# Two steps of a mixture-of-experts layer in one block, its router a step ahead, and another place for the masked column of a hosted Householder reduction

## Chip, cores and metric

The kernel runs on one core of a Trainium2 chip. The time is that of the whole program on the device, in microseconds (us). TensorE (PE) multiplies matrices, VectorE (DVE) and ScalarE (ACT) work elementwise, GpSimd (POOL) takes powers, SyncE (SP) clears semaphores.

## What is computed

Four layers of a graph network with feed-forward parts on x of 32 x 256 rows with 128 features. The change touches the feed-forward part of layer 2, a dense mixture of eight experts with two chosen for each row, and the reduction of a graph Laplacian to tridiagonal form, which layer 3 needs for its eigenvectors and which runs hosted inside that part.

```python
def _L2_ffn_ref(x, Wg, bg, W1, b1, W2, b2):
    xf = x.reshape(-1, D)
    gate_logits = xf @ Wg + bg
    top_w, top_i = jax.lax.top_k(gate_logits, 2)
    top_w = jax.nn.softmax(top_w, axis=-1)
    w_dense = jnp.sum(jax.nn.one_hot(top_i, E) * top_w[..., None], axis=1)
    out = jnp.zeros_like(xf)
    for e in range(E):
        h = jax.nn.gelu(xf @ W1[e] + b1[e], approximate=False)
        out = out + w_dense[:, e:e + 1] * (h @ W2[e] + b2[e])
...
x = x + _L2_ffn_ref(_layernorm(x, axis=-1), ...)
...
_, U = jnp.linalg.eigh(L_norm)
```

## The kernel before

`moe` goes over 16 steps of 512 rows. Each step is one block of five instruction queues, ended by a barrier; the loop body holds two steps and is run four times for the first eight steps and four times for the last eight. Within a block every queue's order is written out by hand, and semaphores join the queues.

A step begins with normalised rows, turned (`xnT`). The router comes first: TensorE multiplies by `wg` (L2066), VectorE adds the bias, takes the two largest logits of eight and their places (L2182 to L2197), ScalarE takes a tanh of their gap, VectorE forms the dense weights `wd` (L2204 to L2215), TensorE turns them (L2092), ScalarE copies, TensorE multiplies them by `b2` (L2099), and VectorE adds the rows to that in `acc` (L2220). Then it takes the statistics of the next step's rows (L174, L177). For each expert e there are four `up` products with 512 columns (L2074), four gelus on ScalarE, sixteen `down` products (L2079) and an addition of the weighted result on VectorE (L2230); the up products of e + 1 run ahead of the down products of e. At the end the sum is copied into x (L2249), and the barrier follows.

The class `Reduction` is hosted in between: 16 Householder reflections a step, numbered n, 256 in all, each a chain that the next one needs.

- `tensor_dots` (L2993): the masked column x, in `xe`, times itself and its first element.
- `vector_v` (L3040 to L3068): the norm (a power on POOL), v in `vb`, scalars in `sc`, and the second half of the last update of the matrix A (L3123).
- `tensor_rows`: v spread over all partitions (L3003), v times A as a row (L3008), and, after ScalarE copied the spread v into `vrow` (L3022), A times v as a column (L3014).
- `vector_w` (L3082 to L3111 and L3099): v times the row, w, the next masked column (L3108) and the first half of the update; `scalar_rows` scales the row on ScalarE (L3024) for the row of w.

Reflection 0 of a step lies in the head. Then each expert hosts an odd one (2e + 1) among the up products of e + 1 and an even one (2e + 2) among its own down products. VectorE puts the addition of expert (n - 3) / 2 between v and w of the odd ones. In the first eight steps the column has two blocks of 128 rows, `tiles` is [0, 1]; in the last eight it has one, [1], so that its products, spreads and updates are half as many or half as wide.

## Time and profile before

| | us |
|---|---|
| median of 3 runs | 5820.2 |
| lowest, highest | 5812.35, 5824.6 |
| the profiled execution | 5827.95 |
| its span | 5826.1 |
| in it, layer 2 feed-forward | 1888.6 |
| in it, all VectorE, TensorE busy | 3912.2, 4259.3 |

The profile is of one execution. A row of the timeline has the start from the span's begin, the length, the engine, the line of the kernel, the operation with what it writes and reads, and the number of instructions merged in the row; in brackets stands how long the engine was idle before it and what it then waited for. The difference of two starts on one engine is what the work in between took with its waits.

### The profile page before, as it was taken

The numbers are of one execution on the slowest core, as the hardware profiler recorded it, in microseconds if no ns is written. First come the engines' busy times: TensorE is split into PE (matmuls) and PEld (weight loads), VectorE is DVE, ScalarE is ACT, GpSimd is POOL, SyncE is SP. The second block draws the span as 40 slices with busy tenths as digits, with TensorE's granted clock in tenths as the row PEclk, the third lists the DMA queues.
The fourth block names the chain that finished last, engine by engine and source line by source line (L and its number), as shares of the span: only waits on it lengthen the run. The fifth ranks groups of instructions, "written<-read, shape, count | busy, mean of one in ns | idle before, by whom it ended". The sixth has DMA issues, their size and how long they took to land. (4 is left out here: it accounts for less than half of the span.)

```text
span 5826.1 us, 86145 instructions
## 1 busy us (share of the span) xinstructions
PE 4259.3 (73%) x25938; PEld 3244.5 (56%) x25938; DVE 3912.2 (67%) x18572; ACT 1856.0 (32%) x4781; POOL 720.5 (12%) x955
## 2 busy tenths in 40 slices
PE   6958888875997899888888888888860010675775
PEld 5746666653665788766666675656540010454564
DVE  6946666633786445487878788878879999344223
ACT  4634444322664455422222223323320000121232
POOL 1001111010000000011111110001010000146332
PEclk9979999988998999899989999999985555898998
DMA  1010000000000000000000000000000000001456
GB/s 35 1 33 1 1 1 1 1 2 9 1 1 25 22 1 1 1 1 1 1 1 1 1 1 1 1 1 1 1 1 0 0 1 0 1 28 45 152 166 190
DMA packets 84826, 107.57 MB, mean 18 GB/s; under 512 B 13064, under 2 KB 64912, under 8 KB 84368
## 3 DMA queue, kind: packets, MB, share of 16 engines
q1 hardware_dynamic: 75152, 82.89, 4.8%
q0 software_dynamic: 9216, 19.19, 0.9%
q8 instruction: 211, 3.46, 0.2%
q14 instruction: 247, 2.02, 0.1%
HBM read 78.68 MB, written 23.37 MB: 18 GB/s over the span
## 5 line engine op out<-in xcount | busy, mean ns | idle before, releaser
L2074 PE MATMUL PS<-xnT,l2f_w 128*128 128x512 f32 x1024 | 553.0, 666 | 0.0
L2079 PE MATMUL PS<-l2f_w,l2f_hT 128*128 128x128 f32 x4096 | 541.8, 289 | 7.0 <-DVE l2f_acc L2230 7.0
L2148 ACT ACTIVATE l2f_hT<-PS,l2f_b 128x512 f32<-128x512 f32 x512 | 351.3, 686 | 576.3 <-PE PS L2074 555.3
L2079 PEld LDWEIGHTS PS<-l2f_w,l2f_hT 128*128 128x128 f32 x4096 | 502.6, 201 | 7.5 <-issue 7.5
L3029 POOL TENSOR_TENSOR hh_scalars<-hh_scalars,hh_half 128x1 f32<-128x1 f32 x256 | 169.5, 662 | 1473.3 <-DVE hh_scalars L3040 1473.3
L1782 PE MATMUL PS<-l2g_hT,l2g_wih 128*128 128x128 f32 (+3 forms) x1152 | 304.6, 416 | 11.7 <-DVE l2g_hT L1918 11.7
L2074 PEld LDWEIGHTS PS<-xnT,l2f_w 128*128 128x128 f32 x1024 | 190.1, 207 | 138.2 <-issue 138.2
L1782 PEld LDWEIGHTS PS<-l2g_hT,l2g_wih 128*128 128x128 f32 x1152 | 220.0, 198 | 62.4 <-DVE l2g_hT L1918 19.8
L1838 ACT ACTIVATE l2g_gates<-PS,l2g_bias 128x128 f32<-128x128 f32 (+3 forms) x576 | 202.1, 424 | 157.6 <-PE PS L1788 120.3
L3003 PEld LDWEIGHTS PS<-ident,hh_v 128*128 128x128 f32 x768 | 114.0, 201 | 215.3 <-DVE hh_v L3056 202.9
L3003 PE MATMUL PS<-ident,hh_v 128*128 128x128 f32 x768 | 150.8, 308 | 98.0 <-DVE hh_v L3056 97.1
L2762 ACT ACTIVATE l3f_hT<-PS,l3f_pk 128x256 f32<-128x256 f32 x284 | 117.4, 470 | 326.3 <-PE PS L2728 324.2
L3014 PEld LDWEIGHTS PS<-hh_v,hh_a 128*128 128x128 f32 x1280 | 180.8, 199 | 68.8 <-ACT hh_v_row L3022 60.4
L3022 ACT ACTIVATE hh_v_row<-PS 128x256 f32<-128x256 f32 (+1 forms) x256 | 84.0, 328 | 398.3 <-PE PS L3003 398.2
L2993 PEld LDWEIGHTS PS<-hh_xe 128*128 128x128 f32 x768 | 112.6, 200 | 169.9 <-issue 101.7
L3024 ACT ACTIVATE hh_p_row<-PS,hh_scalars 128x256 f32<-128x256 f32 (+1 forms) x256 | 107.6, 420 | 307.0 <-DVE hh_scalars L3086 307.0
L3014 PE MATMUL PS<-hh_v,hh_a 128*128 128x1 f32 x1280 | 177.5, 249 | 35.6 <-ACT hh_v_row L3022 25.8
L3739 PE MATMUL PS<-ident,eb_z 128*128 128x128 f32 x4 | 1.1, 427 | 264.8 <-PEq L3176 264.8
L3008 PE MATMUL PS<-hh_a,hh_v 128*128 128x256 f32 (+1 forms) x768 | 192.4, 362 | 0.0
L2993 PE MATMUL PS<-hh_xe 128*128 128x2 f32 x768 | 120.1, 249 | 88.0 <-issue 42.8
L2230 DVE SCALAR_TENSOR_TENSOR l2f_acc<-PS,l2f_wd,l2f_acc 128x128 f32<-128x128 f32 x512 | 144.2, 345 | 41.7 <-PE PS L2079 23.9
L2807 POOL DMA_INDIRECT routed_y<-l3f_y,l3f_slot x142 | 135.9, 957 | 253.2 <-DVE l3f_slot L2784 227.7
(689 smaller groups left out, 10790.0 us busy)
## 6 DMA issues: line engine op xcount, KB each, us to landing
l3f_pk<-L_ffn_pack_dram SPq DMA_DIRECT2D x71, 580.0 KB, 3.9
l3f_xs<-routed_rows SPq DMA_DIRECT2D x71, 132.0 KB, 2.2
l3f_yb<-routed_y SPq DMA_DIRECT2D x32, 256.0 KB, 4.4
l2f_w<-L_ffn_W_dram SPq DMA_DIRECT2D x16, 256.0 KB
out_dram<-x_resident SPq DMA_DIRECT2D x16, 256.0 KB, 4.4
l0f_inw<-L_ffn_hy_in_w_T_dram SPq DMA_DIRECT2D x1, 2336.0 KB, 8.4
routed_y<-l3f_y,l3f_slot POOLq DMA_INDIRECT x142, 3.5
routed_rows<-l3f_rows,l3f_at POOLq DMA_INDIRECT x128, 2.3
```

The lines of the kernel that those rows point to most:

```text
L1782: ins = nc.tensor.matmul(out(g), wih[:, p - 1, g, :], windows(src, p, t), start=(t == 0 or g % 2 == 0), stop=(t == 0))
L1838: nc.scalar.activation(gates[:, c, g, 0:size], PS[:, 3 * c + bank, at:at + size], ACT.Tanh if g == 2 else ACT.Sigmoid, bias=bias[:, 0, p - ...
L2074: nc.tensor.matmul(PS[:, 2 + k, :], w1[:, e, k * PT:(k + 1) * PT], core.xnT[:, :], start=True, stop=True).then_inc(s["h_psum"], 1)
L2079: last = nc.tensor.matmul(PS[:, e_bank(e), t * PT:(t + 1) * PT], hT[:, e % 2, k, t * PT:(t + 1) * PT], w2[:, e, k, :], start=(k == 0), sto ...
L2148: nc.scalar.activation(hT[:, e % 2, k, :], PS[:, 2 + k, :], ACT.Gelu, bias=b1[:, e, k:k + 1]).then_inc(s["gelu_done"], 1)
L2230: nc.vector.scalar_tensor_tensor(out=acc[:, t, :], in0=PS[:, e_bank(e), t * PT:(t + 1) * PT], scalar=wd[:, t, e:e + 1], in1=acc[:, t, :], ...
L2807: nc.gpsimd.indirect_dma_start(out=core.scratch.y[:, :], out_offset=bass.IndirectOffsetOnAxis(ap=slot[:, g, a:a + 1], axis=0), in_=y[:, g ...
L2993: last = nc.tensor.matmul(PS[:, self.small, N:N + 2], self.xe[:, t, 0:1].to_broadcast([PT, PT]), self.xe[:, t, :], start=(t == tiles[0]), ...
L3003: last = nc.tensor.matmul(PS[:, self.small, t * PT:(t + 1) * PT], self.vb[:, t:t + 1].to_broadcast([PT, PT]), self.core.ident[:, :], start ...
L3008: last = nc.tensor.matmul(PS[:, self.wide, c0:N], self.vb[:, t:t + 1].to_broadcast([PT, PT]), self.A[:, t, c0:N], start=(t == tiles[0]), s ...
L3014: last = nc.tensor.matmul(PS[:, self.small, N + 2 + t:N + 3 + t], self.A[:, j, t * PT:(t + 1) * PT], self.vb[:, j:j + 1], start=(j == tile ...
L3029: self.core.nc.gpsimd.tensor_tensor(self.sc[:, 2:3], self.sc[:, 0:1], self.half[:, :], ALU.pow)\
```

## The change

One block holds two steps (`M` = 2), 32 reflections and 16 experts in a row, of which the second eight use the other half of `xn`, `xnT`, `wd` and `acc`. So there are 8 blocks instead of 16, and the loop is run twice in each half. The router of a step is taken out of its head and spread over the step ahead of it: statistics behind v of reflection 0, standardised rows at 2, largest logits at 6, masks at 8, weights at 10, first sum at 14 on VectorE; the transposes, logits, turned weights and products with `b2` on TensorE ahead of the even dot products of experts 1, 2, 5 and 6. A block of its own, `first_gates`, does the first step's router.

In the reduction TensorE no longer spreads v. It spreads the masked column x directly behind the dot products, into the upper half of bank 7, once ScalarE has read the p row of the reflection before from that bank. ScalarE copies it, and VectorE adds the term by which v differs from x in one element (two additions at the end of `vector_v`, in place of a read in `vector_w`). `vrow` has two sets.

```diff
-def moe(core, tag, x, shared, red=None):
+def moe(core, tag, x, red):
+    M, R = 2, red.HH
+    ENDS = M * ALL
...
+        wd = core.sb(st, f"{tag}_wd", [PT, 2, G4, ALL])
+        acc = core.sb(st, f"{tag}_acc", [PT, 2, G4, D])
...
+        def norm_stats(dve, s, q, rows):
+            for t in range(G4):
+                nc.vector.bn_stats(core.bst[:, t, :], rows[:, t, :]).then_inc(s["stats_done"], 1)
+            for t in range(G4):
+                dve.wait_ge(s["stats_done"], G4 * q + t + 1)
+                nc.vector.bn_aggr(core.mv[:, t, :], core.bst[:, t, :]).then_inc(s["stats_ready"], 1)
...
+        def turn_rows(pe, s, q, to):
+            if q:
+                pe.wait_ge(s["acc_ready"], q)
+            for t in range(G4):
+                pe.wait_ge(s["xn_ready"], G4 * q + t + 1)
+                last = nc.tensor.transpose(PS[:, 0, t * PT:(t + 1) * PT], core.xn_all[:, to, t, :], core.ident[:, :])
+            last.then_inc(s["xnT_psum"], 1)
...
+        def gate_logits(pe, s, q, to):
+            pe.wait_ge(s["xnT_ready"], q + 1)
+            for t in range(G4):
+                last = nc.tensor.matmul(PS[:, 0, t * E:(t + 1) * E], core.xnT_all[:, to, t * PT:(t + 1) * PT],
+                                        wg[:, :], start=True, stop=True)
+            last.then_inc(s["lg_psum"], 1)
...
+        def largest(dve, s, q):
+            dve.wait_ge(s["lg_psum"], q + 1)
+            nc.vector.tensor_tensor(lg[:, :, :], PS[:, 0, 0:G4 * E].rearrange("p (t e) -> p t e", t=G4),
+                                    bg[:, :].unsqueeze(1).to_broadcast([PT, G4, E]), ALU.add)\
+                .then_inc(s["lg_ready"], 1)
+            dve.wait_ge(s["lg_ready"], q + 1)
+            for t in range(G4):
+                nc.vector.max(top[:, t, :], lg[:, t, :]).then_inc(s["top_done"], 1)
+            dve.wait_ge(s["top_done"], G4 * (q + 1))
+            nc.vector.tensor_tensor(gap[:, 0, :], top[:, :, 0], top[:, :, 1], ALU.subtract)\
+                .then_inc(s["gap_done"], 1)
+
...
+        def chosen(dve, s, q):
+            for t in range(G4):
+                nc.vector.max_index(idx[:, t, :], top[:, t, :], lg[:, t, :]).then_inc(s["idx_done"], 1)
+            dve.wait_ge(s["idx_done"], G4 * (q + 1))
+            nc.vector.tensor_copy(idxf[:, :, :], idx[:, :, 0:2]).then_inc(s["idxf_done"], 1)
+            dve.wait_ge(s["idxf_done"], q + 1)
...
+        def gates(dve, s, q, to):
+            dve.wait_ge(s["tanh_done"], q + 1)
+            nc.vector.tensor_scalar(wt[:, 0, :], gap[:, 1, :], 0.5, 0.5, ALU.mult, ALU.add).then_inc(s["w0_done"], 1)
...
+        def gates_by_expert(pe, s, q, to):
+            pe.wait_ge(s["wd_ready"], q + 1)
...
+        def sum_of_b2(pe, s, q):
+            pe.wait_ge(s["wT_ready"], q + 1)
...
+        def first_sum(dve, s, q, to, rows):
+            dve.wait_ge(s["b2_psum"], q + 1)
+            nc.vector.tensor_tensor(acc[:, to, :, :], rows, PS[:, 0, :].rearrange("p (t d) -> p t d", t=G4),
+                                    ALU.add).then_inc(s["acc_ready"], 1)
...
+        def first_gates(s):
+            with nc.Block() as block:
...
+                    gates_by_expert(pe, s, 0, 0)
+                    sum_of_b2(pe, s, 0)
+
...
+                def _(dve):
+                    largest(dve, s, 0)
+                    chosen(dve, s, 0)
+                    gates(dve, s, 0, 0)
+                    first_sum(dve, s, 0, 0, X[:, 0:G4, :])
+
+        def body(pair, s, other, tiles):
...
-                    if red:
-                        red.pool_root(pool, s, 0)
-                    ln_pool(core, pool, s)
-                    if red:
-                        for n in range(1, red.HH):
-                            red.pool_root(pool, s, n)
+                    for n in range(M * R):
+                        red.pool_root(pool, s, n)
+                        if n % R == 0:
+                            norm_root(pool, s, n // R)
...
-                    if red:
-
-                        gates_by_expert()
-                        sum_of_b2()
...
+                    for e in range(ENDS):
+                        q, to = e // ALL, (e // ALL + 1) % 2
+                        red.tensor_dots(pe, s, 2 * e + 1, tiles)
+                        if e + 1 < ENDS:
                             up(e + 1, range(0, 2))
-                        if red:
-                            red.tensor_rows(pe, s, 2 * e + 1, tiles)
-                        if ahead:
+                        red.tensor_rows(pe, s, 2 * e + 1, tiles)
+                        if e + 1 < ENDS:
                             up(e + 1, range(2, FK))
-                        if e == ALL - 2:
-                            pe.wait_ge(s["acc_ready"], 1)
-                            ln_tensor(core, pe, s)
+                        if e % ALL == 1:
+                            turn_rows(pe, s, q, to)
+                        if e % ALL == 2:
+                            gate_logits(pe, s, q, to)
+                        if e % ALL == 5:
+                            gates_by_expert(pe, s, q, to)
+                        if e % ALL == 6:
+                            sum_of_b2(pe, s, q)
                         pe.wait_ge(s["gelu_done"], FK * (e + 1))
-
-                        if red and e >= 1:
+                        if e >= 1:
                             pe.wait_ge(s["acc_step"], G4 * e)
-                        if not red and e >= 2:
-                            pe.wait_ge(s["acc_step"], G4 * (e - 1))
-                        if red and e + 1 < ALL:
+                        if e + 1 < ENDS:
                             red.tensor_dots(pe, s, 2 * e + 2, tiles)
                         down(e, 0)
                         down(e, 1)
-                        if red and e + 1 < ALL:
+                        if e + 1 < ENDS:
                             red.tensor_rows(pe, s, 2 * e + 2, tiles)
                         down(e, 2)
                         down(e, 3).then_inc(s["e_psum"], 1)
-                        if e == 0 and not red:
-                            sum_of_b2()
 
...
+                    red.scalar_x_row(act, s, 0, tiles)
                     gelus(0, range(0, 2))
...
+                    for e in range(ENDS):
+                        q, to = e // ALL, (e // ALL + 1) % 2
+                        red.scalar_x_row(act, s, 2 * e + 1, tiles)
+                        if e + 1 < ENDS:
+                            gelus(e + 1, range(0, 2))
+                        red.scalar_p_row(act, s, 2 * e + 1, tiles)
+                        if e + 1 < ENDS:
+                            gelus(e + 1, range(2, FK))
+                        if e % ALL == 1:
+                            turned_rows(act, s, q, to)
+                        if e % ALL == 3:
+                            half_gap(act, s, q)
+                        if e % ALL == 5:
+                            turned_gates(act, s, q)
+                        if e + 1 < ENDS:
+                            red.scalar_x_row(act, s, 2 * e + 2, tiles)
...
+                        if e % ALL == ALL - 1:
+                            dve.wait_ge(s["acc_step"], G4 * (e + 1))
+                            nc.vector.tensor_copy(rows_of(m), acc[:, m, :, :]).then_inc(s["x_done"], 1)
...
+                    for n in range(M * R):
+                        q, to, part = n // R, (n // R + 1) % 2, n % R
+                        reflect(n, red.vector_v)
+                        if n % 2 and n >= 3:
+                            add((n - 3) // 2)
+                        if part == 0:
+                            norm_stats(dve, s, q, rows_of(q + 1))
+                        if part == 2:
+                            norm_rows(dve, s, q, to, rows_of(q + 1))
+                        if part == 6:
+                            largest(dve, s, q)
+                        if part == 8:
+                            chosen(dve, s, q)
+                        if part == 10:
+                            gates(dve, s, q, to)
+                        if part == 14:
+                            first_sum(dve, s, q, to, rows_of(q + 1))
+                        reflect(n, red.vector_w)
+                    add(ENDS - 1)
...
+        first_gates(sets[1])
+        PAIRS = STEPS // M
+        steps(core, sets, PAIRS // 2, lambda p, s, other: body(p, s, other, [0, 1]))
+        steps(core, sets, PAIRS // 2, lambda p, s, other: body(p, s, other, [1]), PAIRS // 2)
...
+        if n:
+            pe.wait_ge(s["hh_p_row"], n)
+        for t in tiles:
+            last = nc.tensor.matmul(PS[:, self.wide, N + t * PT:N + (t + 1) * PT],
+                                    self.xe[:, t, 0:1].to_broadcast([PT, PT]), self.core.ident[:, :],
+                                    start=True, stop=True)
+        last.then_inc(s["hh_x_row"], 1)
...
         pe.wait_ge(s["hh_v_ready"], n + 1)
-        for t in tiles:
-            last = nc.tensor.matmul(PS[:, self.small, t * PT:(t + 1) * PT],
-                                    self.vb[:, t:t + 1].to_broadcast([PT, PT]), self.core.ident[:, :],
-                                    start=True, stop=True)
-        last.then_inc(s["hh_v_row"], 1)
+        pe.wait_ge(s["hh_v_kept"], n + 1)
         for t in tiles:
             last = nc.tensor.matmul(PS[:, self.wide, c0:N], self.vb[:, t:t + 1].to_broadcast([PT, PT]),
                                     self.A[:, t, c0:N], start=(t == tiles[0]), stop=(t == tiles[-1]))
...
-        pe.wait_ge(s["hh_v_kept"], n + 1)
...
+    def scalar_x_row(self, act, s, n, tiles):
 
         nc, PS, c0 = self.core.nc, self.core.PS, tiles[0] * PT
-        act.wait_ge(s["hh_v_row"], n + 1)
-        nc.scalar.activation(self.vrow[:, c0:N], PS[:, self.small, c0:N], ACT.Copy).then_inc(s["hh_v_kept"], 1)
+        act.wait_ge(s["hh_x_row"], n + 1)
+        nc.scalar.activation(self.vrow[:, n % 2, c0:N], PS[:, self.wide, N + c0:2 * N], ACT.Copy)\
+            .then_inc(s["hh_v_kept"], 1)
...
+        dve.wait_ge(s["hh_v_kept"], n + 1)
+        mark(v.tensor_scalar(self.vrow[:, n % 2, bass.ds(k + 1, 1)], sc[:, 1:2], sc[:, 6:7], None, ALU.add))
+        mark(v.tensor_scalar(sc[:, 11:12], sc[:, 1:2], sc[:, 6:7], None, ALU.add))
...
-        dve.wait_ge(s["hh_v_kept"], n + 1)
...
-        mark(v.tensor_scalar(sc[:, 11:12], vrow_k, 1.0, None, ALU.mult))
```

Here is how the rows stand in the queues. TensorE at the head of a step, before, from its first dot products; `hh_xe` is the masked column with its first element, `hh_v` is v, `l2f_w_144` the first weights of the experts, `l2f_w_145` the second.

```order
L2993 MATMUL PS<-hh_xe 128x2 x2
L2066 MATMUL PS<-l2f_wg,xnT 128x8 x4
L2074 MATMUL PS<-xnT,l2f_w_144 128x512 x2
L3003 MATMUL PS<-ident,hh_v 128x128 x2
L3008 MATMUL PS<-hh_a,hh_v 128x256 x2
L3014 MATMUL PS<-hh_v,hh_a 128x1 x4
L2074 MATMUL PS<-xnT,l2f_w_144 128x512 x2
L2092 MATMUL PS<-ident,l2f_wd 8x128 x4
L2099 MATMUL PS<-l2f_b_147,l2f_wT 128x128 x4
L2993 MATMUL PS<-hh_xe 128x2 x2
L2074 MATMUL PS<-xnT,l2f_w_144 128x512 x2
```

And now, at the head of a pair of steps:

```order
L3049 MATMUL PS<-hh_xe 128x2 x2
L3055 MATMUL PS<-ident,hh_xe 128x128 x2
L2190 MATMUL PS<-xnT,l2f_w_144 128x512 x2
L3067 MATMUL PS<-hh_a,hh_v 128x256 x2
L3072 MATMUL PS<-hh_v,hh_a 128x1 x4
L2190 MATMUL PS<-xnT,l2f_w_144 128x512 x2
L3049 MATMUL PS<-hh_xe 128x2 x2
L3055 MATMUL PS<-ident,hh_xe 128x128 x2
L2190 MATMUL PS<-xnT,l2f_w_144 128x512 x2
```

The router's products (L2066, L2092, L2099) are gone from between the dot products of reflections 0 and 1, and the spread (L3003, now L3055) stands behind the dots and reads `hh_xe` instead of standing ahead of the row product and reading `hh_v`.

VectorE at the end of v's part of reflection 2 of the first step, before, where the rows of the next step are standardised (`xn`):

```order
L3065 REGISTER_ALU
L3065 RECIPROCAL hh_tau<-hh_scalars 128x1
L3066 RECIPROCAL hh_scalars<-hh_scalars 128x1
L3068 TENSOR_SCALAR hh_scalars<-hh_scalars 128x1
L185 TENSOR_SCALAR xn<-x_resident,mean_var,rstd 128x128 x4
L3082 SCALAR_TENSOR_TENSOR hh_junk,hh_scalars<-hh_v_row,PS 128x256
L3084 REGISTER_ALU
L3084 TENSOR_SCALAR hh_scalars<-hh_v_row 128x1
```

And now at reflection 8, where the router's masks (`l2f_eq`) are made from the places of the largest logits:

```order
L3131 REGISTER_ALU
L3131 TENSOR_SCALAR hh_v_row<-hh_scalars 128x1
L3132 TENSOR_SCALAR hh_scalars<-hh_scalars 128x1
L3134 TENSOR_SCALAR hh_scalars<-hh_scalars 128x1
L2102 MAX_INDEX l2f_idx<-l2f_top,l2f_lg 128x8 x4
L2104 CAST l2f_idxf<-l2f_idx 128x8
L2107 TENSOR_TENSOR l2f_eq<-l2f_iota,l2f_idxf 128x32 x2
L3147 SCALAR_TENSOR_TENSOR hh_junk,hh_scalars<-hh_v_row,PS 128x256
```

The two additions (L3131, L3132) stand ahead of the last operation of v's part, the read L3084 behind the product with the row is gone, and a part of the router lies between v and w.

## Rows read from the trace of the kernel before

**Rows 1.** Busy time by stretch: the layer 2 feed-forward; the first row names the columns.

```profile
core 0: us, PE busy (x) PEld busy (x) DVE busy (x) ACT busy (x) POOL busy (x), PEclk, DMA share, GB/s
2443.33:4331.91 1888.58, 1621.41 (x9088) 1215.21 (x9088) 1541.87 (x9536) 555.72 (x1076) 189.61 (x288) 0.93 0.00 1
```

**Rows 2.** Timeline of DVE, the end copies of four steps (start us, us, engine, line).

```profile
3232.52 0.43 DVE L2249 COPY x_resident<-l2f_acc 128x512 f32 x1
...
3369.45 0.43 DVE L2249 COPY x_resident<-l2f_acc 128x512 f32 x1
...
3498.64 0.43 DVE L2249 COPY x_resident<-l2f_acc 128x512 f32 x1
...
3600.91 0.43 DVE L2249 COPY x_resident<-l2f_acc 128x512 f32 x1
```

**Rows 3.** Timeline of DVE, one expert with two blocks ([idle before <-releaser]).

```profile
3335.68 0.15 DVE L3040 TENSOR_SCALAR hh_scalars<-PS 128x1 f32<-128x1 f32 x1
...
3339.44 0.42 DVE L3082 SCALAR_TENSOR_TENSOR hh_junk<-hh_v_row,PS 128x256 f32<-128x256 f32 x1 [0.92 <-PE PS L3008]
...
3342.72 0.15 DVE L3040 TENSOR_SCALAR hh_scalars<-PS 128x1 f32<-128x1 f32 x1
...
3349.77 0.15 DVE L3040 TENSOR_SCALAR hh_scalars<-PS 128x1 f32<-128x1 f32 x1
```

**Rows 4.** Timeline of PE in the same stretch.

```profile
3337.72 0.71 PE L3003 MATMUL PS<-ident,hh_v 128*128 128x128 f32 x4 [0.53 <-DVE hh_v L3056]
3338.26 1.03 PE L3008 MATMUL PS<-hh_a,hh_v 128*128 128x256 f32 x4
```

**Rows 5.** Timeline of DVE, one expert with one block.

```profile
3574.84 0.16 DVE L3040 TENSOR_SCALAR hh_scalars<-PS 128x1 f32<-128x1 f32 x1
...
3575.45 0.21 DVE L3049 TENSOR_SCALAR hh_unit_half<-hh_xe,hh_scalars 128x1 f32<-128x1 f32 x1
...
3575.59 0.16 DVE L3050 TENSOR_TENSOR hh_a_masked<-hh_a,hh_after 128x1 f32 x1
...
3576.86 0.14 DVE L3066 RECIPROCAL hh_scalars<-hh_scalars 128x1 f32<-128x1 f32 x1
...
3577.04 0.15 DVE L3068 TENSOR_SCALAR hh_scalars<-hh_scalars 128x1 f32<-128x1 f32 x1
...
3579.87 0.16 DVE L3040 TENSOR_SCALAR hh_scalars<-PS 128x1 f32<-128x1 f32 x1
...
3585.69 0.16 DVE L3040 TENSOR_SCALAR hh_scalars<-PS 128x1 f32<-128x1 f32 x1
```

**Rows 6.** Timeline of PE, the seam between two steps with one block.

```profile
3590.24 0.28 PE L2993 MATMUL PS<-hh_xe 128*128 128x2 f32 x2
...
3601.66 0.35 PE L2993 MATMUL PS<-hh_xe 128*128 128x2 f32 x2 [2.01 <-PEq L2046]
...
3612.09 0.58 PE L2993 MATMUL PS<-hh_xe 128*128 128x2 f32 x2
...
3612.53 3.76 PE L2074 MATMUL PS<-xnT,l2f_w 128*128 128x512 f32 x4
...
3622.00 0.28 PE L2993 MATMUL PS<-hh_xe 128*128 128x2 f32 x2
```

**Rows 7.** Timeline of DVE, the router's work in that seam.

```profile
3604.44 0.19 DVE L2182 TENSOR_TENSOR l2f_lg<-PS,l2f_bg 128x32 f32<-128x32 f32 x1
...
3606.04 0.28 DVE L3082 SCALAR_TENSOR_TENSOR hh_junk<-hh_v_row,PS 128x128 f32<-128x128 f32 x1
...
3608.73 0.17 DVE L2204 TENSOR_SCALAR l2f_wt<-l2f_gap 128x4 f32<-128x4 f32 x1 [0.30 <-ACT l2f_gap L2156]
...
3609.34 0.19 DVE L2215 TENSOR_TENSOR l2f_wd<-l2f_eq 128x32 f32<-128x32 f32 x1
...
3612.39 0.69 DVE L2220 TENSOR_TENSOR l2f_acc<-x_resident,PS 128x512 f32<-128x512 f32 x1 [2.86 <-PE PS L2099]
...
3614.06 0.12 DVE L3040 TENSOR_SCALAR hh_scalars<-PS 128x1 f32<-128x1 f32 x1
```

**Rows 8.** Timeline of ACT, the p row of an odd reflection.

```profile
3583.80 0.37 ACT L3024 ACTIVATE hh_p_row<-PS,hh_scalars 128x128 f32<-128x128 f32 x1 [1.25 <-DVE hh_scalars L3086]
```

220 lines of the change are left out of this document (83 added, 137 removed).

## Prediction

> **What bounds the kernel now.** I read the busy table by stretches first. The layer 2 feed-forward runs from 2443.3 to 4331.9 us, 1888.6 of 5826.1 us, and the diff touches nothing outside it. VectorE is busy for 1542 us of it and TensorE for 1621, so neither is simply full [rows 1]. The end copies of the steps give the period: 129.2 us for a step that follows inside the loop body and 136.9 us for one that starts behind the loop's branch while both 128-row blocks of the matrix are live (first eight steps), and 102.3 us with one block (last eight) [rows 2]. A step holds 16 reflections, two for each expert, so I then looked at one expert of each half.
>
> Two blocks: VectorE takes the dot products (L3040) at 3335.68, 3342.72 and 3349.77. The second interval, 7.05 us, holds an expert's addition and is VectorE from end to end. The first, 7.04 us, has one hole of 0.92 us, in which VectorE waits for TensorE's L3008 [rows 3]. The cause stands on TensorE: L3008 can only start 0.54 us after L3003, the spread of v, which itself waits for v [rows 4].
>
> One block: 10.85 us for an expert, 5.03 and 5.82, VectorE with hardly a hole [rows 5].
>
> Sixteen intervals at these rates are 112.7 us (two blocks, 16 x 7.045) and 86.8 us (one, 8 x 10.85). The rest of a step, 16.5 and 15.5 us, is its seam: the tail in which the last down products and their addition stand alone, the branch and barrier, the router in a chain over four engines, and what follows from it. For one block its parts can be read off. Tail: from the last dot products to those of the next step 11.42 us, 6.0 over a normal 5.4. Head: the first interval is 10.43 us, 5.0 over. Behind it four up products stretch to 3.76 us, TensorE running at 1.2 GHz, the lower level of its granted clock, after it waited for the router, and that interval is 9.91 us, 4.1 over a normal odd one [rows 6]. These make 15.1 of the 15.5.
>
> **The change part by part.**
>
> *The seam, every second time.* Two steps share a block, so 8 seams of 16 are left, and these without the router. In the head, the router's VectorE work goes (below), and its waits for ScalarE and TensorE. What is left of the first interval for one block is a normal even one, 5.03 us [rows 5], and the statistics of the next rows, some 1.1 of the 1.67 us below: I take 6.2 us. So the seam keeps 6.0 + 0.8 = 6.8 us of 15.5 for one block. The low-clock interval goes, since what TensorE did before it was to stand and wait for the router. For two blocks I take off what one block loses (4.2 for the router, 4.1 for the clock): 16.5 - 8.3 = 8.2 us. The bound the other way is that the low level follows the tail's waits too: 4.1 us more each, 33 us over eight blocks.
>
> *The router inside the intervals.* Its instructions do not vanish; they stand now between v and w of the even reflections 0, 2, 6, 8, 10 and 14, on VectorE. From starts on VectorE: logits to both masks 1.60 us (L2182 to L3082), weights 0.61 + 0.19 = 0.80 us, first sum and statistics together 1.67 us: 4.1 us [rows 7]. The standardised rows stood at reflection 2 before and filled the hole there; I take them as long as it, 0.9 us. With two more semaphore waits where the chain is split, 5.2 us a step. One block has no hole: 5.0 us, after 0.2 us for small gaps. Two blocks: the hole of 0.92 us becomes 0.16 us (below) plus some 0.14 us behind it, so about 0.3 is free at each of six places: 5.2 - 1.8 = 3.4 us. Neither end is far: nothing hidden gives 5.2, the old hole gives 5.2 - 5 x 0.9 = 0.7. On TensorE the transposes, logits and bias products go behind the up products of the odd intervals, where VectorE ends last by about a microsecond; I cost them at nothing, and if that cover were gone they would be some 3 us a step.
>
> *The spread behind the dots.* The masked column x goes through TensorE directly behind the dot products, ScalarE copies it, and VectorE adds the one element in which v differs. For TensorE this is the same L3003 pair at another time. Two blocks, even interval: the rows product can start when v is there, so VectorE's L3082 comes 0.54 us earlier [rows 3, 4], and 7.04 becomes 6.50. TensorE keeps the same products and loses its wait for v, 0.53 us in the row of L3003: 7.04 - 0.53 = 6.51, as full as VectorE. What VectorE pays: two additions with a pointer as scalar, one narrow read less. A pointer operation starts its successor 0.14 us later (L3049 to L3050). They stand between L3066 and L3068, which are 0.18 us apart already for a wait, and push L3068 to 0.08 + 0.14 + 0.14 = 0.36: +0.18, minus 0.07 for the read that goes, is +0.11 us [rows 5]. The ends are 0 and 0.28. In two blocks it falls into the hole in even intervals and counts in odd ones: 7.05 + 0.11 = 7.16, so 13.65 us an expert instead of 14.09. With one block it counts in the odd interval and is about paid in the even one by ScalarE's copy not being waited for: 10.8 us.
>
> The Trainium skill (VectorE: DVE Perf Modes, section on the TRN2 errata) gives an instruction from SBUF 58 cycles plus its elements, at 0.96 GHz 0.06 us for one element. By it the two additions would hide nearly whole in the wait that is there, and the change would be -0.05 us instead of +0.11; over 192 intervals that is 31 us less in the sum. The rows show 0.14 us for an operation of this kind, so I keep the row.
>
> *New waits.* The spread of x waits for ScalarE to have read the previous p row, since both lie in one bank of PSUM. Queued behind it on TensorE are up or down products, so all would wait. ScalarE reads that row from 3583.80 for 0.37 us, and the next dot products are read by VectorE at 3585.69, so the product itself issued at about 3585.3: 1.1 us to spare [rows 5, 8]. Nothing. VectorE's wait for the copied column lies some 2 us behind the dots, the copy about 1 us behind them: nothing. The first block of its own ahead of the loop runs the router once as a chain: about the old head, 10.4 us [rows 6], between 6 and 15.
>
> *Sum.* Two blocks, a pair of steps: 16 x 13.65 = 218.4, router 2 x 3.4 = 6.8, seam 8.2, the copy of the first step's rows, now in the middle, 0.5: 233.9. Four pairs 935.6, one loop edge at 136.9 - 129.2 = 7.7: 943.3 us. One block: 16 x 10.8 = 172.8, router 10.0, seam 6.8, copy 0.5: 190.1; four are 760.4, and a loop edge for which I take 4, between 0 and 7.7: 764.4. With 10.4 in front: 1718.1 us against 1888.6, a gain of 170.5. The profiled execution took 5827.95 us (span 5826.1), 7.75 over the median 5820.2. 5827.95 - 170.5 - 7.75 = 5649.7; I say **5649 us**.
>
> **The rivals.**
>
> *The clock stays low at block starts.* For it: the tail and the barrier, where TensorE also waits, are kept. Against: the low interval stands behind the router's waits, not behind the tail. 4.1 x 8 = 33 us: 5682. The Trainium skill (TensorE: Matmul & The Clock Gate, HAM oscillation) has it that a stretch of idleness puts the array back to the slow clock; by that rule the tail alone can do it, and the time would be this rival's.
>
> *The spread is not the wait it looks like.* TensorE has nothing left in the two-block even interval, 6.51 us against 6.50. If it becomes the bound or the chain is held elsewhere, the 0.54 us come back and VectorE's 0.11 are lost everywhere: 64 x 0.45 = 29 us for the half, up to 0.17 more on 128 intervals: 5678 to 5700. The gain from the seams stays.
>
> *Slower than before.* TensorE stands at the new wait for the p row. On ScalarE that read is queued behind two gelus in odd intervals; if they come later because TensorE's products do, each delays the other. To eat 170 us it needs 0.67 us for each of 256 reflections, so ScalarE must be late by 1.1 + 0.67 = 1.8 us. It now ends 1.1 us early [rows 8], and the gelus are where they were. At 2.2 us late the time is 5649 + 256 x 1.1, 5930.
>
> *More than forecast.* The additions hide whole and the router fills more: 31 + 15 us, 5603.
>
> **How the numbers follow.** Forecast as it stands, within 5615 to 5675: 0.60. Clock: 0.12. Spread: 0.15. More than forecast: 0.08. Slower: 0.03, no change 0.02 (a gain lost to a mixture of these). The range 5603 to 5705 leaves out about 0.2 of this. A measurement here tells 0.2% from nothing, about 12 us; all cases but the last two are faster by more: 0.95, 0.02, 0.03.
>
> **What would show it.** In the profile after: end copies of a pair about 234 and 190 us apart; 32 reflections between two seams; the VectorE dots of two-block experts 13.65 us apart, with a hole below 0.2 us ahead of the product with the rows; of one-block experts 10.8; the two additions 0.14 us each; no four up products of 3.76 us in the second interval of a block; no wait of TensorE for the p row. Wrong would be the steps on prices if the even interval stayed at 7.0 us, on seams if the first and last interval of a block were together more than 8 us over two normal ones, and the whole if TensorE waited for ScalarE at the spread.

## The result and the profile after

The changed kernel takes 5652.38 us (median of 4 runs, 5647.01 to 5656.87) against 5821.17 us before on the same chip (5812.35 to 5824.6). The ratio is 0.9712, 95% interval 0.9695 to 0.9729: 169 us, 2.9%, are gone. The forecast was 5649 us, with a range of 5603 to 5705. The profiled execution has a span of 5654.2 us (5656.01 us in all), the one of before 5826.1 us.

The first view is the busy table by stretches, over the whole feed-forward from the first router product to the end of the last copy, and then over the halves with two blocks and with one, counted from the first VectorE read of the dot products (columns as in [rows 1]).

```profile
core 0: us, PE busy (x) PEld busy (x) DVE busy (x) ACT busy (x) POOL busy (x), PEclk, DMA share, GB/s
2451.20:4161.80 1710.60, 1519.76 (x9108) 1166.68 (x9108) 1565.12 (x9815) 547.43 (x1078) 194.57 (x289) 0.97 0.00 1
...
2461.75:3399.36 937.61, 881.46 (x5311) 687.70 (x5312) 863.61 (x5024) 291.39 (x540) 114.84 (x144) 0.98 0.00 1
3399.36:4161.30 761.94, 632.36 (x3774) 474.05 (x3773) 698.43 (x4768) 254.13 (x536) 79.67 (x144) 0.98 0.00 1
```

Against [rows 1] the stage is 178 us shorter, while VectorE is busy 23 us longer, with two additions more and one read less in each reflection. What went is waiting. VectorE is now busy for 92% of both halves, where it was 82% of the stage, and TensorE's mean granted clock rose from 0.93 to 0.97.

Timeline of VectorE, the end copies (they answer [rows 2]), from the half with two blocks and the half with one:

```profile
3164.79 0.43 DVE L2287 COPY x_resident<-l2f_acc 128x512 f32 x1
...
3291.00 0.43 DVE L2287 COPY x_resident<-l2f_acc 128x512 f32 x1 [0.16 <-DVE l2f_acc L2281]
...
3397.86 0.43 DVE L2287 COPY x_resident<-l2f_acc 128x512 f32 x1
...
3587.86 0.43 DVE L2287 COPY x_resident<-l2f_acc 128x512 f32 x1
...
3690.01 0.43 DVE L2287 COPY x_resident<-l2f_acc 128x512 f32 x1 [0.16 <-DVE l2f_acc L2281]
...
3776.80 0.43 DVE L2287 COPY x_resident<-l2f_acc 128x512 f32 x1
```

A pair of steps takes 233.1 us with two blocks and 188.9 with one. The middle copy stands late in its pair, since the additions of a step's last expert now lie in the second reflection of the next step.

Timeline of VectorE, one expert with two blocks (answers [rows 3]):

```profile
3309.03 0.15 DVE L3103 TENSOR_SCALAR hh_scalars<-PS 128x1 f32<-128x1 f32 x1
...
3312.31 0.42 DVE L3147 SCALAR_TENSOR_TENSOR hh_junk<-hh_v_row,PS 128x256 f32<-128x256 f32 x1 [0.31 <-PE PS L3067]
...
3315.63 0.15 DVE L3103 TENSOR_SCALAR hh_scalars<-PS 128x1 f32<-128x1 f32 x1
```

From one read of the dot products to the next it is 6.60 us in this even interval, and the hole ahead of the product with the rows (L3147, was L3082) fell from 0.92 to 0.31. The odd intervals are mostly 7.14 or 7.15. On TensorE in the same stretch (answers [rows 4]):

```profile
3308.51 0.69 PE L3055 MATMUL PS<-ident,hh_xe 128*128 128x128 f32 x4
3309.03 1.95 PE L2196 MATMUL PS<-l2f_w,l2f_hT 128*128 128x128 f32 x16
3311.07 1.13 PE L3067 MATMUL PS<-hh_a,hh_v 128*128 128x256 f32 x4
```

The spread L3055 stands ahead of the down products and carries no wait; the rows product L3067 starts as the down products end. TensorE has no idle time here, so this interval is now TensorE's, not v's.

One block, VectorE, an even reflection with the two additions (answers [rows 5]):

```profile
3405.40 0.16 DVE L3103 TENSOR_SCALAR hh_scalars<-PS 128x1 f32<-128x1 f32 x1
...
3407.13 0.15 DVE L3126 TENSOR_TENSOR hh_v_masked<-hh_v,hh_after 128x1 f32<-128x1 f32 x1
3407.33 0.16 DVE L3128 RECIPROCAL hh_tau<-hh_scalars 128x1 f32 x1
...
3407.48 0.21 DVE L3131 TENSOR_SCALAR hh_v_row<-hh_scalars 128x1 f32 x1
3407.61 0.20 DVE L3132 TENSOR_SCALAR hh_scalars<-hh_scalars 128x1 f32<-128x1 f32 x1
3407.74 0.14 DVE L3134 TENSOR_SCALAR hh_scalars<-hh_scalars 128x1 f32<-128x1 f32 x1
...
3410.26 0.16 DVE L3103 TENSOR_SCALAR hh_scalars<-PS 128x1 f32<-128x1 f32 x1
```

The even interval is 4.86 us (4.84 where the router stands nowhere near), the odd one 5.90: 10.74 for an expert.

TensorE at a seam with one block (answers [rows 6]), and behind it the busy table of the second up products, its granted clock the last column but two (the row of the first ones, at 0.54, stands with the points below):

```profile
3576.05 0.38 PE L3049 MATMUL PS<-hh_xe 128*128 128x2 f32 x2 [0.72 <-DVE hh_xe L3171]
...
3588.62 0.35 PE L3049 MATMUL PS<-hh_xe 128*128 128x2 f32 x2 [2.01 <-PEq L2171]
...
3589.24 3.47 PE L2190 MATMUL PS<-xnT,l2f_w 128*128 128x512 f32 x4
...
3592.91 1.96 PE L2190 MATMUL PS<-xnT,l2f_w 128*128 128x512 f32 x4
3594.84 0.38 PE L3049 MATMUL PS<-hh_xe 128*128 128x2 f32 x2
```

```profile
3592.90:3594.90 2.00, 2.00 (x8) 0.73 (x6) 1.90 (x15) 1.59 (x3) 1.28 (x2) 1.00 0.00 0
```

The seam is 12.57 us from dots to dots and the next interval 6.22, where [rows 6] had 11.42, 10.43 and 9.91. The low clock level is still there right behind the branch, but in the first interval and for 3.5 us only; before it held through the whole second one. It also stands in the last interval of the block, in both kernels; the part on the clock below has the rows.

### The profile page after: what moved, and what is told of

Its sections match the earlier page's. It is cut to its first block and busy times, and to the rows that moved or that the text cites. A ratio compares the mean times of both kernels' runs of the same rounds, so it can differ in the third digit from the quotient of the medians.

```text
span 5654.2 us, 86116 instructions
## 1 busy us (share of the span) xinstructions
PE 4164.4 (74%) x25958; PEld 3203.7 (57%) x25958; DVE 3935.8 (70%) x18851; ACT 1849.6 (33%) x4783; POOL 726.8 (13%) x955
## 5 line engine op out<-in xcount | busy, mean ns | idle before, releaser
L2196 PE MATMUL PS<-l2f_w,l2f_hT 128*128 128x128 f32 x4096 | 524.8, 283 | 6.6 <-DVE l2f_acc L2281 6.6
L2190 PE MATMUL PS<-xnT,l2f_w 128*128 128x512 f32 x1024 | 501.4, 613 | 0.0
L2190 PEld LDWEIGHTS PS<-xnT,l2f_w 128*128 128x128 f32 x1024 | 177.9, 194 | 125.4 <-issue 114.0
L3067 PE MATMUL PS<-hh_a,hh_v 128*128 128x256 f32 (+1 forms) x768 | 196.5, 365 | 29.1 <-DVE hh_v L3119 25.3
L3067 PEld LDWEIGHTS PS<-hh_a,hh_v 128*128 128x128 f32 x768 | 132.6, 192 | 131.3 <-DVE hh_v L3119 111.0
L2281 DVE SCALAR_TENSOR_TENSOR l2f_acc<-PS,l2f_wd,l2f_acc 128x128 f32<-128x128 f32 x512 | 144.2, 344 | 27.0 <-PE PS L2196 14.2
L3072 PE MATMUL PS<-hh_v,hh_a 128*128 128x1 f32 x1280 | 160.3, 236 | 0.0
L3186 DVE SCALAR_TENSOR_TENSOR hh_a<-hh_nw_row,hh_v,hh_a 128x256 f32<-128x256 f32 (+1 forms) x384 | 158.4, 440 | 0.3
```

The lines of the kernel that those rows point to most:

```text
L2190: nc.tensor.matmul(PS[:, 2 + k, :], w1[:, e % ALL, k * PT:(k + 1) * PT], core.xnT_all[:, e // ALL, :], start=True, stop=True)\
L2196: last = nc.tensor.matmul(PS[:, 6, t * PT:(t + 1) * PT], hT[:, e % 2, k, t * PT:(t + 1) * PT], w2[:, e % ALL, k, :], start=(k == 0), stop= ...
L2281: nc.vector.scalar_tensor_tensor(out=acc[:, m, t, :], in0=PS[:, 6, t * PT:(t + 1) * PT], scalar=wd[:, m, t, e % ALL:e % ALL + 1], in1=acc[ ...
L3067: last = nc.tensor.matmul(PS[:, self.wide, c0:N], self.vb[:, t:t + 1].to_broadcast([PT, PT]), self.A[:, t, c0:N], start=(t == tiles[0]), s ...
L3072: last = nc.tensor.matmul(PS[:, self.small, N + 2 + t:N + 3 + t], self.A[:, j, t * PT:(t + 1) * PT], self.vb[:, j:j + 1], start=(j == tile ...
L3186: c = mark(self.core.nc.vector.scalar_tensor_tensor(out=self.A[:, t, c0:N], in0=self.nwrow[:, c0:N], scalar=self.vb[:, t:t + 1], in1=self. ...
```

## The experiments

Three questions: which of the two parts brings what, what a seam costs, and what an addition costs. The runs were made on three other chips, on which the kernel before takes 5844.42, 5836.69 and 5835.24 us, so each is told by its ratio to before on its own chip, and by the length of the stage in its trace (from the first VectorE read of the dots to the last copy; 1887.1 us before, 1699.1 us after, of these 937.6 with two blocks and 761.5 with one).

### Each part alone

The merge alone keeps the column spread and the additions of the kernel before; only the last reflection that closes a block moves:

```diff
-        if n == self.HH - 1:
+        if n == 2 * self.HH - 1:
```

> Two steps in a block and the router a step ahead, as in the changed kernel, but v is spread as before (no spread of the masked column). Theory A, parts of the prediction added: the spread was worth 0.44 us less 0.10 us for each of 64 two-block experts, about 22 us, so this is 5652 + 22 = 5674 us. Theory B, the hole of 0.92 us and the router compete: with v spread as before the hole in two-block even intervals stays, and the router's 5.2 us a step fall into it nearly whole, where the changed kernel pays 3.8 us. Then two-block steps take 16 x 7.045 + 0.7 = 113.4 us against the 113.8 us seen now, one-block steps 86.0 + 5.2 = 91.2 against 92.5: this is 5640 to 5652 us.

The spread alone keeps one step to a block, with the router between blocks, and takes the changed reduction with its two ScalarE copies:

```diff
-                            red.scalar_rows(act, s, 2 * e - 1, tiles)
+                        red.scalar_x_row(act, s, 2 * e - 1, tiles)
...
+                        red.scalar_p_row(act, s, 2 * e - 1, tiles)
```

> The kernel before with the spread of the masked column alone; one step in a block, router in the head. Both theories: in the two-block half an even interval falls from 7.04 to about 6.6 us and an odd one rises by 0.10, in the one-block half an expert stays near 10.8 us. 64 x 0.34 = 22 us less, 5799 us. If the additions on VectorE cost what the 0.14 us rows say and the hole is not in the way, no more than 5 us are lost in the one-block half: 5799 to 5804. Rival, that the wait moves to another product: 5821 us.

The merge alone took 5672.41 us, ratio 0.9704 (0.9686 to 0.9723); the spread alone 5816.7 us, ratio 0.9952 (0.9933 to 0.9971). The merge is nearly the whole gain, and by these ratios the spread adds nothing to it, as theory B of the merge had it. The traces said otherwise (stage 1716.5 us against 1699.1), so both kernels, the changed one and the merge alone, ran again side by side on one chip.

> The changed kernel itself, unaltered, on the same chip and in the same rounds as the merge alone. Theory A (the spread adds nothing on top of the merge, since it trades 0.45 us in the even two-tile intervals against 0.1 us in the odd ones, and the router's work fills the hole of the merge-only kernel anyway): ratio to before within 0.1% of the merge-only kernel's. Theory B (the traces are right: first dots to last copy 1699.1 us in the changed kernel, 1716.5 us in the merge alone, the difference almost all in the four blocks with two tiles, 937.6 against 954.0): the changed kernel is 17 us faster, 0.3% of the span.

> The two-step block with the addition set and the column spread left as they were before (the merge alone), a second time, beside the changed kernel on one chip. Theory A: same as the changed kernel. Theory B: 17 us slower than the changed kernel.

Changed 5656.85 us, 0.9690 (0.9670 to 0.9709); merge alone 5668.97 us, 0.9717 (0.9702 to 0.9732). The slowest run of the changed kernel, 5662.43, is faster than the fastest of the merge, 5665.25, so the order is safe though the two intervals overlap; the difference of the medians is 12 us. Theory A of these two runs, no difference, falls; theory B had 17 us. The busy table has the difference too, first the changed kernel's half with two blocks and with one, then the merge's:

```profile
2459.95:3397.21 937.26, 881.72 (x5311) 688.03 (x5312) 862.72 (x5024) 291.42 (x540) 114.86 (x144) 0.98 0.00 1
3397.21:4157.50 760.29, 632.00 (x3774) 473.73 (x3773) 697.50 (x4768) 254.12 (x536) 79.59 (x144) 0.98 0.00 1
```

```profile
2457.44:3407.71 950.27, 866.26 (x5311) 679.73 (x5312) 852.51 (x4896) 294.68 (x538) 108.03 (x144) 0.98 0.00 1
3407.71:4166.90 759.19, 660.10 (x3774) 475.99 (x3774) 682.89 (x4639) 251.98 (x536) 79.35 (x144) 0.98 0.00 1
```

The spread brings 13 us with two blocks in these two executions and 16 in the first two (937.6 against 954.0). The merge alone differs by 7.0 us between its own two executions, 5.8 of them in the first and last intervals of its blocks, where the low clock level stood for different lengths. In the intervals between these both pairs of traces agree: 16.3 us less with two blocks, about 1 more with one.

Alone, the spread brought 23 us with two blocks (1032.8 against 1055.8) and cost 10 with one (841.6 against 831.3). Of the 10, 6 us are in the odd intervals, mostly for the additions (5.90 for 5.82 in each); the rest lies at the starts and ends of blocks. Its traced execution was the slowest of its four, which may be why its trace shows 13 us where the medians have 28. An interval has here the number, within its step, of the reflection that begins it. The even intervals 2 to 14 of the steps with two blocks tell the two cases apart: the spread takes 22.5 us off them alone and 14.2 on the merge. There the hole of 0.92 us can be filled once, by an earlier rows product or by the router. In the merge alone it is still there in even intervals:

```profile
3319.96 0.42 DVE L3141 SCALAR_TENSOR_TENSOR hh_junk<-hh_v_row,PS 128x256 f32<-128x256 f32 x1 [0.92 <-PE PS L3064]
```

There the even intervals that hold the router take 7.05 to 7.14 us in the first step of a pair (7.40 to 7.44 in interval 2 where the block stands at the start of the loop body), those without 7.08: what the router does on VectorE is all but free. Its products on TensorE are not: the odd intervals with the logits and with the products with `b2`, 5 and 13, take 7.50 and 7.88 us for 7.05, and VectorE waits there for the next dot products. In the changed kernel the even ones take 6.72 to 7.18, those without 6.60, and the odd intervals 5 and 13 take 7.14 and 7.44.

### The price of a seam

The changed kernel with one step in a block (all else kept) and with four:

```diff
-    M, R = 2, red.HH
+    M, R = 4, red.HH
...
-        if n == 2 * self.HH - 1:
+        if n == 4 * self.HH - 1:
```

> The changed kernel with one step in a block (16 blocks, four loop runs in a half), the router still a step ahead. It parts the seam from the router. Theory: eight seams more at the 6.4 us (two blocks) and 4.7 us (one) seen in the changed kernel, 44 us, and four loop edges more at 4 to 8 us, 24 us: 5720 us. Rival, that TensorE's low clock follows the seam itself and not the router's waits: another 4 us for each of 16 seams, 5780 us.

> The changed kernel with four steps in a block: 4 blocks, no loop edge inside a half. Theory, a seam costs what it costs: four seams less, 2 x 6.4 + 2 x 4.7 = 22 us, and two loop edges, 4 to 8 us each: 5618 us. Rival, that longer blocks run into something else (code supply): 5652 us or more.

One step: 5719.86 us, ratio 0.9795 (0.9774 to 0.9815), stage 1764.8, 65.7 more than with two. (By the ratios it is 48 to 61 us, as one takes 0.9712 or 0.9690 for the changed kernel.) The rival, 4 us of low clock more at each of 16 seams and 5780 us, falls. Four steps: 5586.42 us, ratio 0.9559 (0.9541 to 0.9577), stage 1631.3, 67.8 less. Eight seams more cost what was expected (68); four seams less brought twice what was expected (34). And in the four-step trace not the seams alone were shorter: the odd intervals with two blocks were 7.01 us (7.14 with two steps), with one block 5.78 and 4.70 (5.90 and 4.84); only the even ones with two blocks, 6.60, had not moved.

One thing in that kernel is different without being in the diff: with four steps in a block and two parities of semaphores each loop has a single turn, so the index of every column is a constant. To part the two, the changed kernel was written out, two steps to a block as they were:

```diff
-        steps(core, sets, PAIRS // 2, lambda p, s, other: body(p, s, other, [0, 1]))
-        steps(core, sets, PAIRS // 2, lambda p, s, other: body(p, s, other, [1]), PAIRS // 2)
+        for p in range(PAIRS):
+            core.turn(p % 2)
+            body(p, sets[p % 2], sets[1 - p % 2], [0, 1] if p < PAIRS // 2 else [1])
```

> The changed kernel with its eight two-step blocks written out one after the other, so that the index of each column is a constant; no work is left out. Why: the kernel with four steps in a block gained 68 us of the stage in its trace where 34 were expected, and its ordinary intervals between two dot reads on VectorE were shorter too (two-step kernel 7.14-7.15, 6.60, 5.90 and 4.84 us; four-step kernel 7.00-7.01, 6.60, 5.78 and 4.70 us). Its loops have one iteration, so its column indices are constants. Theory A (register arithmetic on VectorE ahead of the instructions with a computed column, L3128, L3131, L3113, costs 0.12-0.14 us of an interval; starts L3126 to L3128 stand 0.205 us apart with it and 0.117 without): this kernel has the four-step kernel's intervals (7.01, 6.60, 5.78, 4.70) with the two-step kernel's seams, the edges of the loops gone too; stage about 1652 us in the trace, 47 less than the changed kernel's 1699, ratio to before about 0.963. Theory B (the shorter intervals come from fewer blocks): intervals as in the changed kernel, only the edges of the two loops gone, 8 to 10 us, ratio about 0.970. This run also parts the four-step kernel's gain: by A 47 of 68 us are constants and loop edges and 21 are the four seams; by B nearly all of it is the seams.

5609.73 us, ratio 0.9609 (0.9596 to 0.9622); stage 1652.2 us, where theory A had 1652. Its intervals are the four-step kernel's, 7.00, 6.60, 5.77 and 4.70. The same reflection's place as above, now without the loop:

```profile
3387.46 0.15 DVE L3127 TENSOR_TENSOR hh_v_masked<-hh_v,hh_after 128x1 f32<-128x1 f32 x1
3387.57 0.16 DVE L3129 RECIPROCAL hh_tau<-hh_scalars 128x1 f32<-128x1 f32 x1
```

From the masked v to tau's reciprocal it is 0.11 us here and 0.20 in the changed kernel; the durations of the instructions did not change. What stood between is seen when one asks the trace for the line of tau in the changed kernel (DVEq is VectorE's sequencer; nanoseconds, least, median and most):

```profile
L3128 DVE RECIPROCAL hh_tau<-hh_scalars x256: 162/164/165, 2463.7 to 4151.0; 128x1 f32 x128
L3128 DVEq ALU_OP  x188: 40/40/47, 2472.8 to 4151.0; - x188
L3128 DVEq FUSED_REGOPS  x68: 53/57/65, 2463.6 to 4145.5; - x68
```

Each of the 256 reciprocals has a register instruction of 40 to 57 ns of its own ahead of it, and in the written-out kernel it has none. The view of busy time leaves them out, so they look like nothing. The clock is no part of this: 0.98 with two blocks and 0.97 with one, against 0.98 and 0.98 in the changed kernel.

So of the four-step kernel's 67.8 us, 46.9 are constants and loop edges, and 20.9 are the four seams, 5.2 each. Of the 46.9, about 10 are the two loop edges (17.94 us from dots to dots where a seam within the body has 13.52, and 15.86 for 12.53, each with a slower first interval behind it). The rest lies in the other intervals: the 240 that are neither first nor last in a block are together 36.5 us shorter. That all of this is register work is argued from the one gap shown and from the edit, which changes nothing else in a block. The one-step kernel fits: eight seams at 5.2 and four more loop edges at 5 are 62 us of its 65.7.

The last step on this way is eight steps in a block, two blocks in all:

> The changed kernel with eight router steps in a block, two blocks for the 256 reflections, written out without a loop. No work is left out. Theory A (each seam between blocks costs 5 to 6.5 us and nothing else changes with the length of a block): against the four-step kernel two seams go, stage 1631 - 10.5 = about 1621 us in its trace, ratio to before about 0.954. Theory B (longer straight stretches of code cost instruction fetch, or the clock's low stretch moves in): at or above the four-step kernel, ratio 0.956 or more.

5571.19 us, ratio 0.9546 (0.9533 to 0.9559); stage 1615.7, 15.6 under the four-step kernel, where 10.5 were expected for two seams. Of the surplus, 1.7 us is the one seam that is left, 11.99 us from dots to dots for 13.64, with the low clock level in it for 3.4 us instead of 6.8. Theory B falls: straight code eight steps long costs nothing that shows. The intervals are the same to 0.01 us, and the granted clock is 1.00 in the first half and 0.99 in the second.

### The price of an addition

One more addition behind L3132, and, as the counterpart, L3132 moved ahead of the wait for tau's sum:

```diff
         mark(v.tensor_scalar(sc[:, 11:12], sc[:, 1:2], sc[:, 6:7], None, ALU.add))
+        mark(v.tensor_scalar(sc[:, 15:16], sc[:, 1:2], sc[:, 6:7], None, ALU.add))
```

```diff
+        mark(v.tensor_scalar(sc[:, 11:12], sc[:, 1:2], sc[:, 6:7], None, ALU.add))
         behind(c_t)
         mark(v.reciprocal(self.tau[:, bass.ds(k, 1)], sc[:, 7:8]))
...
         mark(v.tensor_scalar(self.vrow[:, n % 2, bass.ds(k + 1, 1)], sc[:, 1:2], sc[:, 6:7], None, ALU.add))
-        mark(v.tensor_scalar(sc[:, 11:12], sc[:, 1:2], sc[:, 6:7], None, ALU.add))
```

> The changed kernel with a third addition of one element behind L3132, into a scalar slot that nothing reads: one more instruction of the form that the change put behind the spread. Theory A (an addition of this form costs what the starts show, 0.12-0.13 us, on VectorE's path in the odd two-tile intervals and in all one-tile intervals, 192 of 256; the 64 even two-tile intervals wait for TensorE at L3147 and L3152 and hide it): +23 to +25 us over the changed kernel, ratio to before about 0.975. Theory B (it costs the 0.06 us that neighbouring one-element instructions without a second pointer operand stand apart): +12 us, ratio about 0.973. Theory C (waits behind take all of it up): no change.

> The changed kernel with one of its two additions (L3132, which does not touch the spread row) put ahead of the wait for tau's sum, behind L3126. No work is left out. Theory A (the gap between L3126 and L3128, 0.205 us from start to start, is a wait that holds the whole instruction): each of the 192 intervals that VectorE's path bounds loses 0.12 us, -23 us against the changed kernel, ratio about 0.967. Theory B (the gap is register arithmetic that stands behind the added instruction as before; in the four-step kernel, without that arithmetic, only 0.117 us are left, 0.06 more than an issue needs): at most 0.06 us x 192 = -11 us, ratio about 0.969, or nothing.

The third addition: 5689.22 us, ratio 0.9753 (0.9740 to 0.9766), stage 1727.0, 27.9 us more. The intervals grew from 7.14 to 7.26, from 5.90 to 6.01 and from 4.84 to 4.96, and the even ones with two blocks stayed at 6.60: 0.12 us each, and nothing where TensorE is the bound. In its rows:

```profile
3408.42 0.20 DVE L3132 TENSOR_SCALAR hh_scalars<-hh_scalars 128x1 f32<-128x1 f32 x1
3408.54 0.20 DVE L3133 TENSOR_SCALAR hh_scalars<-hh_scalars 128x1 f32<-128x1 f32 x1
3408.66 0.14 DVE L3135 TENSOR_SCALAR hh_scalars<-hh_scalars 128x1 f32<-128x1 f32 x1
```

The split: 5623.95 us, ratio 0.9632 (0.9619 to 0.9645), stage 1670.2, 28.9 us less. Its rows:

```profile
3405.92 0.15 DVE L3126 TENSOR_TENSOR hh_v_masked<-hh_v,hh_after 128x1 f32<-128x1 f32 x1
3405.99 0.21 DVE L3127 TENSOR_SCALAR hh_scalars<-hh_scalars 128x1 f32<-128x1 f32 x1
3406.14 0.16 DVE L3129 RECIPROCAL hh_tau<-hh_scalars 128x1 f32 x1
```

The addition starts 0.07 us behind L3126, and tau stands where it stood: the median over the 256 reflections is 0.205 us behind the masked v in both kernels, and both have some at 0.22 like this one, where the register instruction is the longer FUSED_REGOPS. The gap held all of it. The intervals fell by 0.12 (7.02, 5.77 and 4.72 us), which is 23 us over 192; of the rest, 1.3 us is one first interval of a block, 6.68 us for 7.99, in which the clock had been low before. Theory B, that the register instruction would queue behind the addition and leave half the price, falls: the two pass beside each other. The place of one line is worth more than four seams (28.9 us against 20.9).

### Both together

Last, two kernels that put this on the eight-step one: with the split, and then with tau's reciprocal, which nothing waits for, moved behind the halving.

```diff
         behind(c_t)
-        mark(v.reciprocal(self.tau[:, bass.ds(k, 1)], sc[:, 7:8]))
         c_tau = mark(v.reciprocal(sc[:, 8:9], sc[:, 7:8]))
...
         c_end = mark(v.tensor_scalar(sc[:, 9:10], sc[:, 8:9], 0.5, None, ALU.mult))
+        mark(v.reciprocal(self.tau[:, bass.ds(k, 1)], sc[:, 7:8]))
```

> The eight-step kernel with L3132 moved ahead of the wait for tau's sum, as in the split kernel. No work is left out. Theory A (with constant columns the gap of 0.117 us before tau takes in about half of the addition, and the spread's addition then lies in the wait for the reciprocal; starts L3126 to the halving 0.39 us instead of 0.49): 0.10 us x 192 = 19 us less than the eight-step kernel, stage about 1597 us in the trace, ratio about 0.951. Theory B (without register arithmetic there is no gap that would hold it): as the eight-step kernel, 0.9546.

> The kernel before this one in the list, with tau's reciprocal, which only memory waits for, moved behind the halving, into the wait that ends the first half of a reflection. No work is left out. Theory A (the second reciprocal starts 0.08 us earlier and all behind it follows, tau itself lies in a wait of 0.178 us): 0.08 us x 192 = 15 us less again, stage about 1582 us, ratio about 0.949. Theory B (the halving is bounded by the spread's addition, or tau now holds up the expert additions or the dot of the rows): no gain.

With the split 5565.16 us, ratio 0.9539 (0.9522 to 0.9555), stage 1607.7: 8.0 us less than the eight-step kernel, where 19 were expected. Without the register instruction the gap is only 0.117 us wide; the addition pushes tau to 0.195 behind the masked v, so 0.08 of its 0.12 us show, and an interval lost 0.03 to 0.05 us and not 0.10. The even intervals with one block and no router lost nothing: they take 4.70 us in all three eight-step kernels, as TensorE has no idle time there between the spread and the next dot products. So they belong to the bounded ones now, like the 6.60 with two blocks, and the 192 intervals of the expectation were too many. With tau behind the halving 5556.40 us, ratio 0.9526 (0.9512 to 0.9541), stage 1597.5: 10.2 us less again, where 15 were expected. It is the fastest, 4.7% and 279 us under before, and 100 us under the changed kernel on the same chip. Its rows in the half with one block, from the masked v on:

```profile
3361.04 0.15 DVE L3129 TENSOR_TENSOR hh_v_masked<-hh_v,hh_after 128x1 f32<-128x1 f32 x1
3361.11 0.20 DVE L3130 TENSOR_SCALAR hh_scalars<-hh_scalars 128x1 f32<-128x1 f32 x1
...
3361.42 0.15 DVE L3136 TENSOR_SCALAR hh_scalars<-hh_scalars 128x1 f32<-128x1 f32 x1
3361.49 0.15 DVE L3137 RECIPROCAL hh_tau<-hh_scalars 128x1 f32<-128x1 f32 x1
```

From L3129 to the halving (L3136) it is 0.38 us; in the changed kernel, L3126 to L3134, 0.61. The intervals of the three eight-step kernels' ratios overlap, so the order among them rests on the traces.

## Why the prediction was right, point by point

**What bounds the kernel.** Right. The gain came out of waits at the seams and the hole in the even intervals, and nothing outside the stage moved: behind the last copy there are 1493.3 us, 1494.6 before.

**The total was better than its terms.** The stage is 1710.1 us from the first router product to the end of the last copy, 8.0 less than the forecast of 1718.1 (the block ahead of the loop took 9.5 of it, 10.4 forecast). That the total came within 4 us of the forecast of 5649 is partly luck: the profiled execution ended only where it did because the stage began 7.9 us later than before (2451.20, was 2443.33). No changed line runs there. The difference is there early, between 200 and 400 us, with a lower granted clock; first the row of before, then the one of after:

```profile
200.00:400.00 200.00, 149.56 (x1192) 121.08 (x1191) 143.48 (x315) 93.35 (x311) 11.99 (x23) 0.85 0.08 24
```

```profile
200.00:400.00 200.00, 155.64 (x1168) 127.26 (x1166) 138.48 (x290) 91.23 (x302) 9.69 (x17) 0.80 0.08 24
```

The twelve traced executions that have the new block ahead of the loop, all alike up to the stage, read their first dots between 2451.6 and 2469.9 us, so a shift of this size between two executions says nothing of a change.

**Seams.** Right in kind, with one term counted twice. With two blocks it is 13.52 us from dots to dots where a normal odd interval is 7.14: 6.4 over, not 8.2. With one block 12.53 for 5.90: 6.6 over, the forecast 6.8. But both forecasts hold the statistics of the next rows in the first interval of the block, 1.1 us, and the router's term holds them again for each step ("first sum and statistics together"). In the trace they are there once, as 6.03 us for 4.84 in the first interval with one block. Over eight blocks this is 9 us too much, about what the stage came out under the forecast. Without them the forecasts are 7.1 and 5.7, so with two blocks the seam was too dear by 0.7 and with one too cheap by 0.9. The latter is mostly the clock: in [rows 6] the closing down products took 5.44 us, here 6.35 (below).

**Router in the intervals.** With one block 4.7 us in the first step of a pair (90.6 us for 16 reflections, less 8 x 10.74), 5.0 forecast. With two blocks 1.7 us where the clock is high (111.7 less 8 x 13.75), 3.4 forecast. Both figures are helped by interval 1 of a block, which has no addition and is 1.03 and 0.53 us under a normal odd one; the six intervals with the router on VectorE are 5.6 to 5.7 and 1.9 us over. Even so the term for two blocks was mis-sized: the hole that is left is 0.31 us and not 0.16, a second one stands ahead of L3152, and in interval 6 only 0.20 of the logits' work shows. The second step of a pair takes about 1.7 us more, with the copy and late additions in it; 0.5 was put down for the copy. And the products on TensorE, put at nothing, show at one place with two blocks. The products with `b2` (L2139) end after VectorE's part of interval 13, which takes 7.44 us for 7.14, 2.4 us over eight steps:

```profile
2791.74 1.15 PE L2139 MATMUL PS<-l2f_b,l2f_wT 8*128 8x128 f32 x8
...
2793.47 0.16 DVE L3103 TENSOR_SCALAR hh_scalars<-PS 128x1 f32<-128x1 f32 x1 [0.21 <-PE PS L3049]
```

**The spread.** The hole closed from 0.92 to 0.31 and the even interval went to 6.60; 6.50 had been forecast. The row of TensorE had said 6.51 and was read as a tie. It is the bound: the rows product waits for the down products ahead of it. The odd interval is 7.15, forecast 7.16. An expert takes 13.75 us, 0.10 more than forecast, 6 us over the half. What the sum had given the spread beside the merge was about 10 us: 64 x 0.44 us, less 8 x 2.7 for the hole that the router could no longer use, and 3 us with one block. The two kernels side by side gave 12.

**The additions.** The two start 0.13 and 0.12 us ahead of what follows, 0.14 forecast, and the odd interval grew by 0.10, 0.11 forecast. The kernel with a third one shows that the price is real in the 192 intervals that VectorE bounds, and only there. The Trainium skill (VectorE: DVE Perf Modes, section on the TRN2 errata) gives 58 cycles and one for the element, by estimate 0.06 us; here it measures 0.12, and the measurement decides.

**New waits.** Nothing, as forecast: TensorE has no idle time ahead of the spread L3055 in any of its 768 products.

**The clock.** The forecast had the low level gone from the seam. It is not: the first up products behind a branch take 3.47 us for 1.88, at a clock of 0.54. Of the seven block starts behind the first, four are low and three not; here the two starts of either kind with one block that stand behind no loop edge:

```profile
3589.20:3592.70 3.50, 3.50 (x8) 1.54 (x7) 2.95 (x22) 0.96 (x2) 0.54 (x1) 0.54 0.03 7
...
3972.00:3975.50 3.50, 3.50 (x14) 1.76 (x12) 2.96 (x22) 1.65 (x3) 0.55 (x1) 1.00 0.03 7
```

The code of the two is the same, and TensorE had waited 2.01 us ahead of either. The second execution of this kernel has the same four low; why these four stays open. So the rival had the right event and the wrong price: where the clock is low the first interval is 6.25 us for 6.03, or 7.99 for 6.80 with two blocks, and at the two loop edges 6.76 and 9.19, in all some 4.5 us of its 33. VectorE's statistics of the next rows stand in that interval and may cover the rest; this was not tested.

The larger part stands in the last interval of a block, and the prediction misread it: it held that the low interval stands behind the router's waits and not behind the tail. In the tail of [rows 6], ahead of the router, the granted clock is already 0.50 (the first row below). The same goes for the two ends ahead of the starts above (the next two rows), and in every trace of this study for every end of a block. TensorE had waited there, 1.25 us for v and 1.64 for `acc` in the changed kernel, ahead of the 32 down products that close the block:

```profile
3594.66:3598.07 3.41, 3.41 (x19) 3.41 (x18) 2.03 (x13) 0.69 (x2) 0.00 (x0) 0.50 0.02 5
```

```profile
3578.77:3585.59 6.82, 5.33 (x25) 5.37 (x26) 3.87 (x23) 0.37 (x1) 0.00 (x0) 0.50 0.00 0
...
3964.47:3967.89 3.42, 3.42 (x19) 3.42 (x18) 1.97 (x12) 0.14 (x1) 0.00 (x0) 0.50 0.00 0
```

```profile
3580.26 6.35 PE L2196 MATMUL PS<-l2f_w,l2f_hT 128*128 128x128 f32 x32 [1.64 <-DVE l2f_acc L2281]
...
3964.02 5.44 PE L2196 MATMUL PS<-l2f_w,l2f_hT 128*128 128x128 f32 x32 [1.64 <-DVE l2f_acc L2281]
```

The two seams are 12.53 and 11.62 us long: the 0.91 between them is the 0.91 between the two groups of products, since the last addition, the copy and the barrier wait for them. At the high level 16 such products take 1.95 us, so the low level costs a block end with one block 1.5 to 2.4 us by estimate. Most of this was in the seam of before already, and with it in the forecast, so the time did not move to the rival's 5682. The Trainium skill (TensorE: Matmul & The Clock Gate, section on HAM oscillation), by which idleness puts the array back to the slow clock, agrees with every block end and with four starts of seven.

**Loop edges.** 5.6 us with two blocks (7.7 forecast) and 5.0 with one (4): pairs of 238.7 and 193.9 us for 233.1 and 188.9. These were taken from before as they stood. What they are made of, and that the same loop costs 0.12 to 0.14 us in most intervals by its register instructions, was not seen; it did not touch the forecast, since before and after both pay it.

## What to carry to other kernels

Two repairs of one hole do not add up: price the second with the hole that the first leaves (here 14.2 of 22.5 us in the even intervals). A trace of one execution can differ from the next by as much as the effect (7.0 us here for the merge alone), so compare the intervals that the change is about, and not only the whole stage. A loop's price is not only its branch: look in the trace for the sequencer's instructions on a line whose start is later than any wait explains, and try the loop written out before rearranging its body. An independent instruction belongs into the start-to-start gap ahead of a dependent one, and what the gap holds is read from starts, not from the waits that a view names.

## What the runs showed of the hardware

An address computed from the loop index costs a sequencer instruction of 40 or 57 ns (medians of its two kinds) on VectorE (L3128). Where it stands behind a wait it is on the path: 0.09 us from start to start at that place, 0.12 to 0.14 us in an interval that VectorE bounds, some 37 us over 256 reflections. It can lie beside a compute instruction: with an addition of 0.12 us in the same gap, tau started no later (0.205 us in both kernels).

Straight code cost nothing that shows: eight steps written out in one block ran at the same intervals as two. The granted clock was high through nearly the whole stage once the seams were gone, 1.00 and 0.99 in the halves of the eight-step kernel, 0.92 and 0.93 before. At each block end that is left the low level stands for 3.4 us or more, in all traces. Its length differs between executions of one kernel, and the seam's with it: in the one-step kernel, seams within the loop body with two blocks take 14.0 and 14.2 us where it stands for 6.8, and 12.6 and 12.7 where it stands for 3.4.
